# Four stages of an eight-core graph-network kernel reordered: half tiles in the threshold layer, no DMA for the last two head chunks, a fused leaky relu, 256-column pieces in the causal layer

**Profiler page.** How to read it: one execution, slowest core, us unless ns; L and a number is a source line. 1 busy time by engine, 2 the same in 40 slices (tenths; PEclk the granted TensorE clock), 3 DMA queues, 4 the chain that set the end, 5 groups by cost and what they waited for, 6 DMA issues and landing times. The chain is left out here.

```text
span 475.6 us, 6395 instructions; the slowest of 8 cores (468.6 to 475.6 us)
## 1 busy us (share of the span) xinstructions
PE 416.8 (88%) x2178; PEld 314.8 (66%) x2178; DVE 368.2 (77%) x591; ACT 335.7 (71%) x522; POOL 240.9 (51%) x191
## 2 busy tenths in 40 slices
PE   6897899989979999999999999999988876893991
PEld 4545568767766787878787878788745665632650
DVE  6776969999658989899998989899747877736113
ACT  4477898899537888889898989889746842862331
POOL 3549899995016064646666665656726004451001
PEclk9667999999859999999999999999999996996997
DMA  5996200000000011011111100111000000000000
GB/s 99 281 197 127 60 2 1 0 1 0 2 0 0 24 22 24 23 24 24 22 22 24 17 11 18 24 24 23 24 1 0 1 0 2 1 0 1 0 0 22
DMA packets 14242, 13.68 MB, mean 29 GB/s; under 512 B 8642, under 2 KB 9858, under 8 KB 14210
## 3 DMA queue, kind: packets, MB, share of 16 engines
q1 hardware_dynamic: 11906, 6.99, 8.1%
q0 software_dynamic: 2304, 6.29, 5.8%
HBM read 15.08 MB, written 0.29 MB: 32 GB/s over the span
## 5 line engine op out<-in xcount | busy, mean ns | idle before, releaser
L1073 DVE TENSOR_TENSOR heads_PTl<-heads_T_ps,heads_PTh 128x512 fp32r<-128x512 f32 x128 | 83.9, 688 | 8.5 <-ACT heads_PTh L966 8.5
L1068 DVE CUSTOM_DVE_ANT_0 heads_neg<-heads_S_ps,program_mask 128x1024 f32<-128x1024 f32 x64 | 77.8, 1219 | 9.3 <-PE heads_S_ps L871 8.5
L975 ACT ACTIVATE heads_P<-heads_neg,heads_nmax 128x1024 f32<-128x1024 f32 x64 | 74.2, 1160 | 12.8 <-DVE heads_nmax L1068 10.3
L966 ACT ACTIVATE heads_PTh<-heads_T_ps 128x512 fp32r<-128x512 f32 x128 | 69.1, 590 | 13.4 <-PE heads_T_ps L883 13.3
L269 POOL TENSOR_TENSOR first_y<-first_y,first_e 128x1024 f32<-128x1024 f32 x31 | 73.4, 2393 | 4.3 <-ACT first_e L527 3.8
L871 PE MATMUL heads_S_ps<-heads_x_cols,heads_y_st 128*128 128x512 f32 x256 | 70.7, 399 | 3.3 <-DVE heads_y_st L1031 2.6
L883 PE MATMUL heads_T_ps<-program_ident,heads_P 128*128 128x128 f32 x512 | 68.4, 274 | 2.0 <-DVE heads_PTl L1073 2.0
L883 PEld LDWEIGHTS heads_T_ps<-program_ident,heads_P 128*128 128x128 f32 x512 | 59.4, 140 | 13.1 <-DVE heads_PTl L1073 5.0
L871 PEld LDWEIGHTS heads_S_ps<-heads_x_cols,heads_y_st 128*128 128x128 f32 x256 | 47.1, 188 | 18.4 <-DVE heads_y_st L1031 5.6
L894 PE MATMUL heads_O_ps<-heads_PTh,heads_x_rows 128*128 128x512 f32 x128 | 56.1, 438 | 0.3 <-DVE heads_att L1042 0.3
L1019 POOL TENSOR_TENSOR heads_cat<-heads_pos,heads_leak 128x512 f32<-128x512 f32 x14 | 18.0, 1289 | 65.6 <-ACT heads_leak L991 65.6
(11 more groups left out here) (367 smaller groups left out, 807.6 us busy)
## 6 DMA issues: line engine op xcount, KB each, us to landing
program_adjT<-in_adjT_dram POOLq DMA_DIRECT2D x8, 512.0 KB, 10.0
heads_rB<-row_dram SPq DMA_DIRECT2D x15, 256.0 KB, 3.9
program_mask<-in_adj_dram POOLq DMA_DIRECT2D x8, 256.0 KB, 19.0
program_wT<-in_WhT_dram SPq DMA_DIRECT2D x2, 256.0 KB
program_w_twice<-in_L_gnn_Wh_dram SPq DMA_DIRECT2D x2, 256.0 KB
program_x<-in_x_dram SPq DMA_DIRECT2D x1, 256.0 KB, 2.9
first_y<-in_HT_dram SPq DMA_DIRECT2D x1, 256.0 KB, 5.8
first_raw_h<-in_H_dram SPq DMA_DIRECT2D x1, 256.0 KB, 6.9
```

What stands on the lines that cost most here:

```text
L966: act.activation(PTh[n % 4][:, :], t_bank(t_item(n // 8, n % 8))[:, :], ACT.Copy).then_inc(pt_hi, 1)
L975: act.activation(P[c % 2][:, i % 4, :], neg[i % 2][:, :], ACT.Exp, bias=nmax[:, i % 2, :], scale=-1.0, accum_out=den[c % 2][:, i % 4:i % 4 ...
L1068: dve.tensor_tensor_reduce(neg[i % 2][:, :], S_ps[r % 2][:, :], k.mask[:, i, :], -1.0, 3.0e38, ALU.add, ALU.min, nmax[:, i % 2, :]).then_i ...
L1073: dve.tensor_tensor(PTl[n % 4][:, :], t_bank(t_item(n // 8, n % 8))[:, :], PTh[n % 4][:, :].bitcast(F32), ALU.subtract).then_inc(pt_lo, 1)
```

**Starting point.**

| | us |
|---|---|
| median of 3 runs (range) | 476.99 (476.31 to 477.93) |
| profiled execution | 477.37 |
| its span, slowest core; the cores | 475.6; 468.6 to 475.6 |
| PE busy | 416.8 (88%) |
| DVE busy | 368.2 (77%) |
| ACT busy | 335.7 (71%) |
| POOL busy | 240.9 (51%) |

**Reference program.**

```python
# heads and output layer: 8 heads of 128, then one of 64
def gat_layer(x, graph, W, b):
    h = x @ W
    s = einsum('bnd,bmd->bnm', h, h) * graph
    s = where(s == 0.0, NEG_INF, s)
    return einsum('bnm,bmd->bnd', softmax(s, axis=2), h) + b
cat = concat(gat_layer(x, adj, Wh[i], bh[i]) for i in range(8))
out = leaky_relu(gat_layer(leaky_relu(cat, 0.01), adj, W_out, b_out), 0.01)

# threshold layer
e = s1[:, :, None] + s2[:, None, :]            # s1 = h @ a1, s2 = h @ a2
e = where(e > 0, e, 0.2 * e)
att = softmax(where(adj > 0.5, e, NEG_INF), axis=2)
out = elu(einsum('bij,bjc->bic', att, h))

# causal layer
v = x.at[:, 0].set(intervention_value)
for _ in range(3):
    effects = einsum('nm,bmd->bnd', adj, v)
    h = relu(concat([v, effects]) @ W1.T + b1)
    v = h @ W2.T + b2
out = v
```

**Modification.** First layer: the first four squares of the head weights move behind the gate's products, half of the gate's products move ahead of the transposes, and the constants for the two-pass leaky relu are gone. Heads: one Prelu pass writes the activated chunk (GpSimd copies and splits it); the last two chunks take their reciprocals by transposes, are projected without a split, and are added to the accumulator in PSUM, in the banks that the output layer goes on with; the first half is split there. Output layer: the row products take the last head's part as a second product. Threshold layer: scores are raised in half tiles over three banks, the second half's are interleaved with the first half's exponentials and products, VectorE adds every second half tile, and the elu drops its minimum pass. Causal layer: the hidden layer in two pieces of 256 columns in separate banks, the second piece's relu on VectorE, the bias of a step added by a product, the copies for the next step read from PSUM, and in the last step weights and addend centred ahead, so that no mean has to be taken.

```diff
...
             for n in range(2):
                 pe.wait_ge(S["part_done"], PAIRS + n)
                 turn(PAIRS - 1, n).then_inc(S["turned"], 1)
-            pe.wait_ge(S["late_in"], 16 * 23)
-            pe.wait_ge(S["share_done"], 1)
-            square_of(0)
+            def own_part(tiles):
+                for t in tiles:
+                    pe.matmul(d_ps[:, t:t + 1], ti[:, tile(t)], half_av[:, 0:1], start=(t == 0), stop=False, skip_group_check=True)
...
                 pe.wait_ge(S["gT_done"], n + 1)
                 pe.matmul(ug_ps[:, ch], fcW[0:64, :], gT[:, ch], start=True, stop=True).then_inc(S["ug_f"], 1)
-            pe.wait_ge(S["av_wide"], 3)
-            for t in range(NT):
-                pe.matmul(d_ps[:, t:t + 1], ti[:, tile(t)], half_av[:, 0:1], start=(t == 0), stop=False, skip_group_check=True)
+            own_part(range(4, NT))
             for n in range(2):
                 pe.wait_ge(S["tg_done"], n + 1)
                 if n == 1:
...
                 last.then_inc(S["d_f"], 1)
+            pe.wait_ge(S["late_in"], 16 * 23)
+            pe.wait_ge(S["share_done"], 1)
+            square_of(0)
...
                 dve.scalar_tensor_tensor(out=k.x[:, t, :], in0=gated[:, t, :], scalar=0.5, in1=level[:, t, :], op0=ALU.mult,
                                          op1=ALU.add).then_inc(norm.centred, 1)
+            norm.spreads(dve, 0)
+            norm.spreads(dve, 1)
             for n, ch in enumerate(HALVES):
-                norm.spreads(dve, n)
                 dve.wait_ge(S["G_hi"], n + 1)
                 low_half = k.g_stack[64:128, 4 * n:4 * n + 4, :].rearrange("p h c -> p (h c)")
                 dve.tensor_tensor(low_half, squares_ps[64:128, ch], low_half.bitcast(F32), ALU.subtract)
-            for n in range(2):
                 norm.scale(dve, n)
...
                                              start=(j == 0 and part is PTh), stop=(j == 7 and part is PTl))
                         last.then_inc(av_done, 1)
-                c = (s - 12) // 4
-                if s % 4 == 0 and 0 <= c < CHUNKS - 1:
+                c = CHUNKS - 1 if s == SLOTS + 6 else (s - 12) // 4
+                if s % 4 == 0 and 0 <= c < CHUNKS - 2:
                     pe.wait_ge(w_split, 4)
                     pe.wait_ge(parts_done, c + 1)
...
                         last = pe.matmul(t_bank(z_item(c))[:, :], part[:, c // 2, :], att_parts[:, :], start=(part is w_hi),
                                          stop=(part is w_lo))
                     last.then_inc(z_filled, 1)
-                c = CHUNKS - 1
                 if s == SLOTS + 2:
-                    pe.wait_ge(r_ready, c + 1)
                     pe.wait_ge(s_taken, item(HEADS - 1, NT - 1) + 1)
-                    for q in range(4):
-                        last = pe.transpose(last_row[:, tile(q)], rden[c % 2][:, q:q + 1].broadcast_to([128, 128]), k.ident[:, :])
-                    last.then_inc(row_f, 1)
+                    pe.wait_ge(acc_done, CHUNKS - 3)
+                    pe.matmul(h_ps[:, HALVES[0]], k.two[:, :], k.acc[:, HALVES[0]], start=True, stop=False)
                 if s == SLOTS + 6:
-                    pe.wait_ge(pos_done, 1)
-                    t_free(pe, h2_item(c - 1))
-                    pe.matmul(t_bank(h2_item(c - 1))[0:F, :], k.w_out[:, c // 2, :], pos[:, :], start=True, stop=False)
-                    pe.wait_ge(z_done, c)
-                    pe.matmul(t_bank(h2_item(c - 1))[0:F, :], k.w_out[:, c // 2, :], leak[:, :], start=False, stop=True).then_inc(h2_done, 1)
+                    pe.wait_ge(z_done, CHUNKS - 1)
+                    pe.matmul(h_ps[:, HALVES[0]], k.w_out[:, HEADS - 1, :], k.last[0][:, :], start=False, stop=True).then_inc(h_first, 1)
+                if s in (SLOTS + 4, SLOTS + 6):
                     pe.wait_ge(att_done, c + 1)
                     t_free(pe, z_item(c))
                     pe.matmul(t_bank(z_item(c))[:, :], k.w_twice[:, c // 2, :], att[:, :], start=True, stop=True).then_inc(z_filled, 1)
+                if s in (SLOTS, SLOTS + 2):
+                    n = (s - SLOTS) // 2
+                    c = CHUNKS - 2 + n
+                    pe.wait_ge(r_ready, c + 1)
+                    pe.wait_ge(s_taken, item(HEADS - 1, NT - 2) + 1)
+                    for q in range(4):
+                        last = pe.transpose(last_row[n][:, tile(q)], rden[c % 2][:, q:q + 1].broadcast_to([128, 128]), k.ident[:, :])
+                    last.then_inc(row_f, 1)
                 c = (s - 15) // 4
                 if s % 4 == 3 and 0 <= c < CHUNKS - 2:
...
                     last.then_inc(h2_done, 1)
-            c = CHUNKS - 1
-            pe.wait_ge(pos_done, 2)
-            t_free(pe, h2_item(c))
-            pe.matmul(t_bank(h2_item(c))[0:F, :], k.w_out[:, c // 2, :], last_pos[:, :], start=True, stop=False)
+            pe.wait_ge(acc_done, CHUNKS - 2)
+            pe.matmul(h_ps[:, HALVES[1]], k.two[:, :], k.acc[:, HALVES[1]], start=True, stop=False)
             pe.wait_ge(z_done, CHUNKS)
-            pe.matmul(t_bank(h2_item(c))[0:F, :], k.w_out[:, c // 2, :], last_leak[:, :], start=False, stop=True).then_inc(h2_done, 1)
+            pe.matmul(h_ps[:, HALVES[1]], k.w_out[:, HEADS - 1, :], k.last[1][:, :], start=False, stop=True)
         @block.scalar
         def _(act):
...
                                    accum_out=den[c % 2][:, i % 4:i % 4 + 1]).then_inc(exp_done, 1)
-                if s == SLOTS + 3:
-                    act.wait_ge(row_f, 1)
-                    act.activation(last_rB[:, :], last_row, ACT.Copy).then_inc(row_wide, 1)
+                if s in (SLOTS, SLOTS + 3):
...
+                    act.activation(last_rB[n][:, :], last_row[n], ACT.Copy).then_inc(row_wide, 1)
                 c = CHUNKS - 1 if s == SLOTS + 6 else (s - 12) // 4
+                if s == SLOTS + 6:
+                    act.wait_ge(h_first, 1)
+                    act.activation(k.hi_lo[0:64, HALVES[0]], h_ps[:, HALVES[0]], ACT.Copy).then_inc(split_hi, 1)
                 if s == SLOTS + 6 or (s % 4 == 0 and 0 <= c < CHUNKS - 1):
                     act.wait_ge(z_filled, c + 1)
-                    to_pos, to_leak = (pos, leak) if c < CHUNKS - 1 else (last_pos, last_leak)
-                    if c < CHUNKS - 1:
-                        wait(act, summed, c)
-                    first = act.activation(to_pos[:, :], t_bank(z_item(c))[:, :], ACT.Relu, bias=k.bias_parts[:, c // 2, 0:1],
-                                           scale=LEAK_UP)
-                    if c >= CHUNKS - 2:
-                        first.then_inc(pos_done, 1)
-                    act.activation(to_leak[:, :], t_bank(z_item(c))[:, :], ACT.Identity, bias=k.bias_parts[:, c // 2, 1:2],
-                                   scale=LEAK).then_inc(z_done, 1)
+                    if c < CHUNKS - 2:
+                        wait(act, cat_done, c)
+                    act.activation((cat if c < CHUNKS - 2 else k.last[c % 2])[:, :], t_bank(z_item(c))[:, :], ACT.Prelu,
+                                   bias=k.bh[:, c // 2:c // 2 + 1], alpha=LEAK).then_inc(z_done, 1)
+                if s == SLOTS + 6:
+                    act.wait_ge(split_hi, 1)
+                    act.activation(k.lo_hi[64:128, HALVES[0]], k.hi_lo[0:64, HALVES[0]].bitcast(F32), ACT.Copy)
         @block.gpsimd
...
-                if c == CHUNKS - 2:
-                    break
                 pool.wait_ge(z_done, c + 1)
-                wait(pool, cat_done, c)
-                pool.tensor_tensor(cat[:, :], pos[:, :], leak[:, :], ALU.add)
                 wait(pool, h2_done, c - 1)
-                pool.tensor_tensor(cat_hi[c % 2][:, :], pos[:, :], leak[:, :], ALU.add).then_inc(summed, 1)
+                pool.tensor_copy(cat_hi[c % 2][:, :], cat[:, :]).then_inc(summed, 1)
                 pool.wait_ge(summed, c + 1)
                 pool.tensor_tensor(cat_lo[c % 2][:, :], cat[:, :], cat_hi[c % 2][:, :].bitcast(F32), ALU.subtract).then_inc(cat_done, 1)
             release(k)
...
                     wait(dve, z_filled, c)
-                    if c == CHUNKS - 1:
-                        dve.wait_ge(row_wide, 1)
-                        dve.tensor_tensor(att[:, :], O_ps[:, :], last_rB[:, :], ALU.mult).then_inc(att_done, 1)
+                    if c >= CHUNKS - 2:
+                        dve.wait_ge(row_wide, c - CHUNKS + 3)
+                        dve.tensor_tensor(att[:, :], O_ps[:, :], last_rB[c % 2][:, :], ALU.mult).then_inc(att_done, 1)
...
                         dve.reciprocal(rden[c % 2][:, :], den[c % 2][:, :]).then_inc(r_ready, 1)
-                if s >= SLOTS + 8:
-                    c = s - SLOTS - 8 + CHUNKS - 2
-                    mine = k.acc[0:F, HALVES[c % 2]]
-                    dve.wait_ge(h2_done, c + 1)
-                    dve.wait_ge(acc_done, c - 1)
-                    dve.tensor_tensor(mine, t_bank(h2_item(c))[0:F, :], mine, ALU.add).then_inc(acc_done, 1)
+                if s == SLOTS + 8:
```

(238 more changed lines are left out.)

113 lines of the change are left out of this document (62 added, 51 removed).

**Estimate beforehand.** TensorE was taken to bound the long head loop and the threshold layer's value products. Gains of 1.5 + 2.5 + 0.9 + 2.0 + 0.3 = 7.2 us gave 469.8 us, range 465.5 to 474.0.

**Effect.** Run time went down by 1.2%.

| | before | after |
|---|---|---|
| median, us (range) | 476.65 (476.07 to 477.93) | 471.02 (470.27 to 471.23) |
| ratio (95% interval) | | 0.988 (0.9862 to 0.9897) |
| span of the profiled execution, us | 475.6 | 469.5 |
| PE, DVE, ACT, POOL busy, us | 416.8, 368.2, 335.7, 240.9 | 413.4, 365.0, 326.7, 209.4 |

A forecast was written before the change was run, and what follows sets the result against it.

The forecast's parts named there:

- Fused leaky relu: Long head loop: one ScalarE pass and one GpSimd sum fewer in each of 14 chunks, mostly into slack; 1.5 us gained.
- The seam: Last chunk's normalisation to output layer's first masked score: PSUM accumulation, early split, one product fewer per path; 2.5 us gained.
- The threshold layer's half tiles: Threshold layer: value products start some 4.4 us earlier, seven score groups move behind; TensorE's total bounds, gain nil.
- The elu's shorter end: End of the threshold layer: the shorter elu tail gives 0.9 us.
- The causal steps: Causal layer: bias addition (0.42 us) leaves the chain, folded product (1 us) enters, 256-column pieces give that back; even.
- The causal end: Causal layer after its last product: two additions, two sums and two centrings go; 2.0 us gained.
- The first layer's tail: End of the first layer: its reordered operations give 0.3 us.
- A slower kernel, through the clock and the folded product: Whole kernel: TensorE's pauses and busier chain lower the clock, folded product costs 1 us per step; 479 us; slower 0.03.

**Why the prediction was right within its range, and wrong in three of its terms.**

The kernel went from 476.65 to 471.02 us, ratio 0.988 (0.9862 to 0.9897), where 469.8 us had been forecast: a gain of 5.6 us and not of 7.2. The main cause is the seam between the heads and the output layer: with the new heads and output layer alone the kernel was 3.2 us faster (ratio 0.9932). The new causal layer alone gave 1.9 us (0.9952), all of it behind its last product, and the first layer's new order alone 1.7 us (0.9968). The threshold layer's half tiles took 2.3 us back, by the cores' traces: with whole tiles put back the changed kernel took 469.9 us.

- **Fused leaky relu, counted at 1.5 us: wrong, the loop did not gain.** Alone it made 1.0008 of the time (0.9989 to 1.0027). The loop between the heads' first and last masked score took 191.0 us on every core before and with it, to 0.1 us, while ScalarE's busy time in 190 us fell from 165.10 to 157.80 and GpSimd's from 103.53 to 78.85. TensorE was busy for 185.64 of these 190.00 us at the full granted clock, as the prediction had read, and still it counted a gain on another engine. What the pass gave stands behind the loop, in the drain, and only on cores where a row of reciprocals came through DRAM in time: 0.6 us there, lost on the others in waits of up to 1.66 us for that DMA.
- **The seam, counted at 2.5 us: right in its mechanism, undersized.** From the last chunk's normalisation to the output layer's first masked score it went from 11.95 to 7.17 us. The extra TensorE work ahead of it cost 1.4 us, where the prediction had put about 1, and the doubled row products 0.4. Net 2.9 us. What it did not name is that the drain also became steady: with two row transposes in place of the last DMA, the stretch up to the last normalisation took 16.83 to 16.90 us on all 32 cores profiled with it. With the DMA it mostly took 15.4 us, but with only the first layer reordered it took 18.38 us on one core, the slowest one, where VectorE waited 1.26 us for the DMA and the granted clock fell behind that wait.
- **The threshold layer's half tiles, counted at nil: this step failed.** The prediction argued that TensorE's total is the bound, so that what starts earlier ends the same. It left out what the new order adds around that total. The first product came 3.9 us earlier in the mean, but from there to the transposes of the second result it took 21.77 in place of 15.46 us. Seven score groups, 4.7 us together, moved behind the first product, and the head start bought with them was only 3.9, since TensorE's pause before that product grew (2.34 against 1.82 us on one core). Two waits of 0.27 and 0.31 us came in where the second half's row of offsets is copied only after seven exponentials, with GpSimd standing idle for it from 407 to 415 us. And on three of eight cores the clock fell behind the pause, 1.7 us each. With that pause filled by dummy products these three took 21.13 us as the others did, so the clock's share is 0.6 us in the mean, and the order's 1.7 to 1.8. The elu's shorter end gave 1.1 us, counted at 0.9.
- **The causal steps, called even: right.** The kernel lost the bias addition between steps and took the product with the folded weights into the chain. One step took 8.52 us (the first ScalarE copy of the values at 443.41 and at 451.93) against 8.58 before (the bias additions at 448.66 and 457.24), and from the layer's start to the last product group it was 27.86 against 27.89.
- **The causal end, counted at 2.0 us: right.** From the last product group to the last scaling 6.42 became 4.46 us: with weights and addend centred ahead, no mean is taken behind the last product.
- **The first layer's tail, counted at 0.3 us: far undersized.** Half of the gate's products (1 us at full clock) left the path between the second projection and the gate. On core 3 the second gate came 9.74 us after the last column transposes began, where it had come after 10.94; 1.0 us of this stood at the first gate already. The rest is the clock: in the last 2 us before the second gate its mean was 0.50 to 0.55 on seven of eight cores before, and 0.58 to 1.00 on all cores after. The moved squares gave 0.35 us of this back on five cores and at most 0.14 on the three where the clock had been higher. The prediction gave no working for its 0.3.
- **A slower kernel, through the clock and the folded product:** the clock did fall behind the new pause in the threshold layer, on three cores, 1.7 us each. The folded product cost nothing net. The time did not come near the 479 us named for this case.

That the total came as near as it did is partly luck. The two terms counted too high, 1.5 us for the relu and the missing 2.4 for the half tiles, met three that were too low, 0.4 us at the seam, 1.4 in the first layer and 0.2 in the elu.

**What to carry to other kernels.**

Look for the gain where a stage's chain lies bare, at drains, seams and the last operations; 12 us of series work between two stages gave 4.8 us here, and 25 us of GpSimd's work taken out of the loop gave the loop nothing. Where one engine is busy 98% of a long loop at full clock, count nothing for relief of the others. When work of the bounding engine is moved behind its first dependent step, count the head start against the moved work, and then every wait that the new order has at its joints. Where the slowest core is the measure, look at a stretch on all cores before a transfer in it is called free: here it cost nothing on most cores and up to 3 us on one.

**What the runs showed of the hardware.**

The head loop was 190.9 to 191.1 us on every core, in all eight kernels, so the differences between the cores of one execution, up to 8.3 us, come from elsewhere. Most of them stand in the first layer, ahead of its tail. There the granted clock differs between cores; these are cores 3 and 4 of the kernel before:

```profile
0.00:119.50 119.50, 103.33 (x549) 75.19 (x550) 98.95 (x116) 92.33 (x97) 89.75 (x64) 0.90 0.35 77
```

```profile
0.00:114.50 114.50, 96.80 (x549) 70.51 (x550) 98.56 (x116) 91.76 (x97) 89.69 (x64) 0.96 0.37 80
```

The same 549 records of TensorE took 103.33 us at a mean clock of 0.90 and 96.80 us at 0.96. This stretch was 5.0 us longer on core 3, and its whole span 7.0 us longer. The tail is another place where the clock falls. Here is core 3 of the changed kernel, by stretches of 2 us:

```profile
124.00:126.00 2.00, 2.00 (x17) 1.86 (x16) 1.52 (x3) 0.74 (x2) 0.00 (x0) 1.00 0.00 0
126.00:128.00 2.00, 1.65 (x10) 1.61 (x9) 0.85 (x2) 0.17 (x1) 0.00 (x0) 0.67 0.00 0
128.00:130.00 2.00, 2.00 (x11) 2.00 (x11) 1.53 (x4) 0.91 (x4) 0.42 (x1) 0.50 0.00 0
130.00:132.00 2.00, 1.66 (x8) 1.36 (x7) 1.20 (x3) 0.89 (x2) 1.62 (x2) 0.50 0.00 0
```

The granted clock goes from 1.00 to 0.50 (2.4 to 1.2 GHz) while TensorE is recorded busy nearly all the time, with products of one column before the fall. In the kernel before, on the same core, the 8 matmul records of the first gate took 1.03 us at 1.00, and the 8 of the second, from 128.60 on, 1.84 us. The Trainium skill, "TensorE: Matmul & The Clock Gate", section "What's actually happening", says that the clock gate has these two levels and that the slower one is the default, which activity lifts. The rows of 0.50 and 1.00 agree on the levels; on activity they are no plain case of it, as TensorE was recorded busy for 2.00 of 2.00 us at 0.50 from 128 to 130.

Half tiles also have a price on ScalarE: one raised score tile of 1024 columns took 1.12 us, one of 512 columns 0.69, so two halves take 0.26 us more. The Trainium skill, "ScalarE: Activation LUTs", section "Rules for kernel authors", states about 0.3 us for each activation and 0.83 ns for each element, by which an estimate is 1.15 and 0.72 us; these rows agree within 0.04.
